# Attention: two places of two PSUM banks for the maxima, three single banks for the probabilities, one row tile on each

### What is the reference?

```
def _L0_attn_ref(x, Wq, bq, Wk, bk, Wv, bv, Wo, bo):
    ...
    q = (x @ Wq.T + bq).reshape(b, l, h, hd).transpose(0, 2, 1, 3)   # k and v likewise; l=1024, h=32, hd=16
    scores = jnp.einsum('bhqd,bhkd->bhqk', q, k) / math.sqrt(hd)
    causal = jnp.tril(jnp.ones((l, l), bool))
    scores = jnp.where(causal, scores, -jnp.inf)
    att = jax.nn.softmax(scores, axis=-1)
    out = jnp.einsum('bhqk,bhkd->bhqd', att, v)
    out = out.transpose(0, 2, 1, 3).reshape(b, l, d)
    return out @ Wo.T + bo

x = x + 0.5 * _L0_ffn_ref(_layernorm(x), ...)
x = x + _L0_attn_ref(_layernorm(x), Wq, bq, Wk, bk, Wv, bv, Wo, bo)
x = x + 0.5 * _L0_ffn_ref(_layernorm(x), ...)
```

### Which lines change?

- The maxima go through a ring of two places of two banks (banks 0 to 3), the exponentials through three single banks (4 to 6), and the output sums are in bank 7. Transposes have no bank of their own and take a turn in the maxima's ring.
- A step of the maxima now holds both pairs of one row tile e, and a step of the exponentials one bank. `round_of` issues in turn a matmul of the maxima on row tile e and one of the exponentials on row tile 1 - e. A unit has 20 rounds, 18 of them with maxima; it has 40 exponentials of at most 128x512 where it had 20 of at most 128x1024.
- The diagonal blocks are four steps of their own: four wide mask matmuls first, then eight score matmuls of 128 columns, and one reduction. A join takes the maximum over the kinds.
- Both parts of the negated maximum are made on VectorE. `values` is called for one key tile at a time, over more rounds, and three buffers of probabilities stand where four stood.

```diff
-PBUF = 4
+PBUF = 3
...
-FIRST = [(0, 3, (0,), 0, 512), (0, 3, (1,), 0, 512), (0, 2, (0,), 0, 384), (0, 2, (1,), 0, 384),
-         (0, 1, (0, 1), 0, 256), (0, 0, (0, 1), 0, 128)]
-TOP_JOBS = FIRST + [(1, q, (r,), 0, CH) for q in range(CT) for r in range(PAIRS)] + [
-    (1, q, pairs, CH, w) for _, q, pairs, _, w in FIRST]
-EXP_JOBS = [(s, pairs) for s, (c, kt) in enumerate(STEPS)
-            for pairs in (((0, 1),) if kt >= CT * c + 2 else ((0,), (1,)))]
-NJ = len(EXP_JOBS)
-assert len(TOP_JOBS) == NJ
-LAST_JOB = [max(i for i, (s, _) in enumerate(EXP_JOBS) if s == step) for step in range(NS)]
-DIAG_JOBS = [i for i, (s, _) in enumerate(EXP_JOBS) if s in DIAG]
-VALUES = {2: (10, 11), 5: (0, 1), 8: (2, 3), 11: (4, 5), 15: (6, 7), 19: (8, 9)}
+LOW = [("one", e, ((0, 3, 0, 384), (0, 1, 0, 128))) for e in range(2)]
+MID = [("one", e, ((0, 2, 0, 256), (1, 2, CH, 256))) for e in range(2)]
+FULL = [("one", e, ((1, q, 0, CH),)) for q in range(CT) for e in range(2)]
+HIGH = [("one", e, ((1, 3, CH, 384), (1, 1, CH, 128))) for e in range(2)]
+DIAGONAL = [[("diag", c, r) for r in range(PAIRS)] for c in range(2)]
+RING = (LOW + [("turn", 1)] + MID + DIAGONAL[0] + [("out", 1)] + FULL[0:2] + [("turn", 0)] + FULL[2:5] + [("out", 0)]
+        + FULL[5:8] + HIGH + DIAGONAL[1])
+FIRST = LOW + MID + DIAGONAL[0] + FULL[0:2] + [("turn", 0)] + FULL[2:8] + HIGH + DIAGONAL[1]
+LAST = [("turn", 1), ("out", 1), ("out", 0), ("out", 1)]
+JOIN_AT = {0: DIAGONAL[0][-1], 1: DIAGONAL[1][-1]}
+NR, NF = len(RING), len(FIRST)
+assert NR % 2 == 0 and NF % 2 == 1
+EXPS = []
+for _s, (_c, _kt) in enumerate(STEPS):
+    if _kt < CT * _c + 2:
+        EXPS += [(_s, e, (r,)) for e in (1, 0) for r in range(PAIRS)]
+    else:
+        EXPS += [(_s, e, (0, 1)) for e in (0, 1)]
+NE = len(EXPS)
+EXP_BANKS = 3
+assert NE % EXP_BANKS == 1 and NPACK == EXP_BANKS and NS % PBUF == 0
+LAST_EXP = [max(j for j, job in enumerate(EXPS) if job[0] == s) for s in range(NS)]
+ROUNDS = NE // 2
+BESIDE = {0: 0, 1: 1, 2: 3, 3: 4, 4: 5, 5: 6, 6: 8, 7: 9, 8: 11, 9: 12, 10: 13, 11: 15, 12: 16, 13: 17, 14: 18, 15: 19,
+          18: 20, 19: 21}
+AFTER = {1: 2, 5: 7, 7: 10, 10: 14}
+VALUES = {0: 10, 1: 11, 3: 0, 5: 1, 6: 2, 7: 3, 9: 4, 11: 5, 13: 6, 15: 7, 17: 8, 19: 9}
+assert sorted(list(BESIDE.values()) + list(AFTER.values())) == list(range(NR))
...
-        PLACES, O_BANK, TURN_BANK = 3, 6, 7
+        PLACES, EXP_BANK, O_BANK = 2, 4, 7
...
-        probs = sb("probs", [P, PBUF, PAIRS, 2, CH])
-        top = sb("top", [P, 4, HG * CT])
+        probs = sb("probs", [P, PBUF, 2, PAIRS, CH])
+        top = sb("top", [P, 5, HG * CT])
+        BELOW, DIAG_OF, BEFORE = (0, 3), (1, 2), 4
+        peak = sb("peak", [P, 2, HG * CT])
...
+        place_made, place_taken = events("place_made"), events("place_taken", ahead=PLACES)
+        peak_ok = [events(f"peak_ok{c}") for c in range(2)]
+        s_made, s_taken = events("s_made"), events("s_taken", ahead=EXP_BANKS)
+        neg_hi = events("neg_hi")
...
+        def place_of(n):
+            return n % PLACES
+        def first_place(n):
+            return (n + 1) % PLACES
+        def exp_bank(r, j):
+            return EXP_BANK + (r + j) % EXP_BANKS
...
             def exps(u, r, j):
-                s, pairs = EXP_JOBS[j]
+                s, e, pairs = EXPS[j]
                 w = step_width(s)
-                if pairs[0] == 0:
+                if j == 0 or EXPS[j - 1][0] != s:
                     act.wait_ge(*pv_made[u * NS + s - PBUF])
-                act.wait_ge(*s_made[u * NJ + j])
-                act.activation(probs[:, s % PBUF, pairs[0]:pairs[-1] + 1, :, 0:w].rearrange("p r e n -> p e r n"),
-                               heads_of(exp_place(r, j), pairs, w), ACT.Exp).then_inc(s_taken.sem, 1)
+                act.wait_ge(*s_made[u * NE + j])
+                act.activation(probs[:, s % PBUF, e, pairs[0]:pairs[-1] + 1, 0:w],
+                               ps[:, exp_bank(r, j), 0:len(pairs) * w].rearrange("p (r n) -> p r n", r=len(pairs)),
+                               ACT.Exp).then_inc(s_taken.sem, 1)
...
-            def negate(u, c):
-                act.wait_ge(*turned[2 * u + c])
-                act.wait_ge(*neg_in[c][u - 1])
-                act.activation(neg_top[:, c, 0, :], ps[0:HG * CT, TURN_BANK, 0:P], ACT.Copy,
-                               scale=-1.0).then_inc(neg_hi.sem, 1)
             def unit(u, r, i, first, last):
-                for j in range(NJ):
+                for j in range(NE):
                     exps(u, r, j)
-                    if j == 1:
-                        negate(u, 1)
-                    if j == 3 and not first:
+                    if j == 4 and not first:
                         take_out(u - 1, 1)
-                    if j == 9:
+                    if j == 16:
...
+                first_tile = top[:, BELOW[c], :].rearrange("p (n q) -> p n q", q=CT)[:, :, 0:1]
+                dve.memset(first_tile, FMIN).then_inc(o_clear.sem, 1)
...
+            def maxima(job, place):
+                banks = ps[:, 2 * place:2 * place + 2, :]
+                if job[0] == "diag":
+                    _, c, r = job
+                    dst = kinds(DIAG_OF[c], 1, 1)[:, :, r, 0, :]
+                    dve.tensor_reduce(dst, banks.rearrange("p e (q n) -> p e q n", n=P), AX.X,
+                                      ALU.max).then_inc(place_taken.sem, 1)
+                elif job in MID:
+                    _, e, parts = job
+                    dst = kinds(BELOW[0], BELOW[1] - BELOW[0], 2)[:, e, :, :, parts[0][1]]
+                    dve.tensor_reduce(dst, banks.rearrange("p r (c n) -> p r c n", c=2), AX.X,
+                                      ALU.max).then_inc(place_taken.sem, 1)
+                else:
+                    _, e, parts = job
+                    at = 0
+                    for c, q, a, w in parts:
+                        kind = BEFORE if a == 0 and c == 1 else BELOW[c]
+                        last = dve.tensor_reduce(kinds(kind, 1, 1)[:, e, :, 0, q], banks[:, :, at:at + w], AX.X, ALU.max)
+                        at += w
+                    last.then_inc(place_taken.sem, 1)
+            def join(n, c):
+                dve.wait_ge(*place_taken[n])
+                src = (top[:, 0:2, :], top[:, 2:5, :])[c]
+                dve.tensor_reduce(peak[:, c, :], src.rearrange("p k n -> p n k"), AX.X, ALU.max).then_inc(peak_ok[c].sem, 1)
+            def negate(u, c, place):
+                turned = ps[0:HG * CT, 2 * place, 0:P]
+                dve.wait_ge(*neg_in[c][u - 1])
+                dve.tensor_scalar(neg_top[:, c, 0, :], turned, -1.0, None, ALU.mult).then_inc(neg_hi.sem, 1)
                 dve.wait_ge(*neg_hi[2 * u + c])
-                dve.scalar_tensor_tensor(out=neg_top[:, c, 1, :], in0=ps[0:HG * CT, TURN_BANK, 0:P], scalar=-1.0,
+                dve.scalar_tensor_tensor(out=neg_top[:, c, 1, :], in0=turned, scalar=-1.0,
                                          in1=neg_top[:, c, 0, :].bitcast(F32), op0=ALU.mult,
-                                         op1=ALU.subtract).then_inc(neg_lo.sem, 1)
-            def rows_out(u, c):
-                dve.wait_ge(*o_made[2 * u + c])
-                banks = ps[:, TURN_BANK, :].rearrange("p (n v) -> p n v", v=32)
-                dve.reciprocal(inv[:, c, :].unsqueeze(2), banks[:, :, HD:VC]).then_inc(inv_ok.sem, 1)
+                                         op1=ALU.subtract).then_inc(place_taken.sem, 1)
...
+            def take(job, n, place, u, first):
+                dve.wait_ge(*place_made[n])
+                if job[0] == "turn":
+                    negate(u + (1 - job[1]), job[1], place)
+                elif job[0] == "out":
+                    if first and job[1] == 1:
+                        dve.wait_ge(*place_taken[n - 1])
+                        dve.sem_inc(place_taken.sem, 1)
+                    else:
+                        rows_out(u - job[1], job[1], place)
+                else:
+                    maxima(job, place)
+                    for c in range(2):
+                        if job == JOIN_AT[c]:
+                            join(n, c)
             def unit(u, r, i, first, last):
-                for j in range(NJ):
-                    if not last:
-                        maxima(u + 1, j, top_place(r, j))
-                    if j == 1:
-                        negate_rest(u, 1)
-                    if j == 7 and not first:
-                        rows_out(u - 1, 1)
-                    if j == 10 and not last:
-                        negate_rest(u + 1, 0)
-                    if j == 13:
-                        rows_out(u, 0)
-                if not last:
-                    join_top(u + 1)
-            for j in range(NJ):
-                maxima(0, j, first_place(j))
-                if j == 10:
-                    negate_rest(0, 0)
-            join_top(0)
+                for n, job in enumerate(LAST[0:-1] if last else RING):
+                    take(job, ring_at(u, n), place_of(n), u, first)
...
```

(203 more changed lines are left out.)

94 lines of the change are left out of this document (32 added, 62 removed).

### What did one profiled run look like?

The page is one execution under the profiler, slowest core; times in us unless marked ns, Lnnn a source line. Parts: engine busy times, 40 slices in busy tenths (PEclk is TensorE's granted clock), DMA queues, the critical chain, the costliest instruction groups (busy, mean ns, idle before and its releaser), DMA issues. The chain is left out here.

```text
span 980.9 us, 17439 instructions
## 1 busy us (share of the span) xinstructions
PE 852.4 (87%) x5968; PEld 516.5 (53%) x5968; DVE 597.1 (61%) x793; ACT 402.4 (41%) x535; POOL 201.8 (21%) x361
## 2 busy tenths in 40 slices
PE   6899999999788988888897988888888888599997
PEld 4778777877543343343343443344334333388886
DVE  4675557454486567757756666657667762256654
ACT  2323122121125555546644555546556567311121
POOL 5222333311010121121121121121112112133311
PEclk9999999999858799979969799979989999799999
DMA  9653452615845516615633624633753500624411
GB/s 288 187 130 142 120 183 69 185 59 137 228 61 63 70 24 86 84 33 64 88 44 47 84 44 51 89 50 41 88 67 48 63 14 11 161 61 128 106 65 43
DMA packets 105849, 88.39 MB, mean 90 GB/s; under 512 B 73868, under 2 KB 74892, under 8 KB 105788
## 3 DMA queue, kind: packets, MB, share of 16 engines
q1 hardware_dynamic: 105788, 87.51, 44.8%
HBM read 52.51 MB, written 34.34 MB: 89 GB/s over the span
## 5 line engine op out<-in xcount | busy, mean ns | idle before, releaser
L951 DVE TENSOR_REDUCE b_top<-ps 128x2 f32<-128x1024 f32 (+2 forms) x320 | 347.3, 1113 | 154.0 <-PE ps L1016 80.4
L911 ACT ACTIVATE b_probs<-ps 128x1024 f32<-128x1024 f32 (+1 forms) x320 | 298.9, 938 | 253.5 <-PE ps L1030 251.0
L897 POOL TENSOR_SCALAR_AFFINE_SELECT b_probs<-b_probs 128x256 f32<-128x256 f32 (+1 forms) x192 | 92.5, 482 | 483.8 <-ACT b_probs L911 483.3
L1030 PE MATMUL ps<-b_q_pack,b_k_pack 50*128 50x512 f32 (+1 forms) x480 | 100.0, 442 | 45.8 <-DVE b_top L951 43.7
L1044 PE MATMUL ps<-b_probs,b_v_pack 128*17 128x512 f32 (+1 forms) x960 | 110.2, 585 | 0.0
L1008 PE MATMUL ps<-b_k_pack,b_q_pack 48*128 48x512 f32 (+1 forms) x480 | 102.4, 431 | 5.0 <-issue 5.0
L1030 PEld LDWEIGHTS ps<-b_q_pack,b_k_pack 50*128 50x128 f32 x480 | 46.2, 204 | 78.6 <-DVE b_top L951 77.0
L1030 PE MATMUL ps<-early_q_pack,early_k_pack 50*128 50x512 f32 (+3 forms) x288 | 58.9, 441 | 26.6 <-DVE b_top L951 24.0
L1008 PEld LDWEIGHTS ps<-b_k_pack,b_q_pack 48*128 48x128 f32 x480 | 50.9, 209 | 58.1 <-issue 38.5
L1016 PE MATMUL ps<-hide,pick 64*128 64x128 bf16 (+1 forms) x1024 | 73.1, 227 | 0.0
L1008 PE MATMUL ps<-early_k_pack,early_q_pack 48*128 48x512 f32 (+3 forms) x288 | 64.7, 456 | 9.3 <-PEq L226 6.3
(11 more groups left out here) (121 smaller groups left out, 1144.6 us busy)
## 6 DMA issues: line engine op xcount, KB each, us to landing
q_scr<-a_parts SPq DMA_DIRECT2D x16, 512.0 KB, 4.4
k_scr<-a_parts SPq DMA_DIRECT2D x16, 512.0 KB, 2.8
b_q_pack<-q_scr SPq DMA_DIRECT2D x60, 128.0 KB, 5.6
b_k_pack<-k_scr SPq DMA_DIRECT2D x60, 128.0 KB, 5.8
early_q_pack<-q_scr SPq DMA_DIRECT2D x36, 128.0 KB, 5.5
early_k_pack<-k_scr SPq DMA_DIRECT2D x36, 128.0 KB, 5.7
v_scr<-a_v_tile SPq DMA_DIRECT2D x16, 272.0 KB, 5.3
a_x_in<-x SPq DMA_DIRECT2D x16, 256.0 KB, 2.7
```

Source lines behind the costliest of these rows:

```text
L897: pool.affine_select(out=diagonal, in_=diagonal, compare_op=ALU.is_ge, fill=0.0, base=0, pattern=[[0, 2 * len(pairs)], [1, P]], channel_mu ...
L911: act.activation(probs[:, s % PBUF, pairs[0]:pairs[-1] + 1, :, 0:w].rearrange("p r e n -> p e r n"), heads_of(exp_place(r, j), pairs, w), ...
L951: dve.tensor_reduce(dst, heads_of(place, pairs, w), AX.X, ALU.max).then_inc(top_taken.sem, 1)
L1030: mm = pe.matmul(ps[:, 2 * place + e, n * w:(n + 1) * w], k_pack[r][rows, pair, kt * P:(kt + 1) * P], q_pack[r][rows, c, pair, CH - w:CH], ...
```

### How long did it take before?

| | |
|---|---|
| time, median of 3 runs | 979.23 us (973.42 to 984.54) |
| the profiled execution's own time | 982.61 us |
| its span | 980.9 us |
| stage B, about | 326 to 884 us of the span |
| PE busy | 852.4 us (87%) |
| DVE busy | 597.1 us (61%) |
| ACT busy | 402.4 us (41%) |
| POOL busy | 201.8 us (21%) |

### What did the forecast say?

TensorE was taken to bound stage B (busy 474 of 558 us); about 29 us of work plus 3.5 us idle made a unit 32.5 us, 2.4 us less, 38 us over 16 units: 941 us, range 905 to 980.

### Faster or slower?

The changed kernel takes 926.04 us (median of 4 runs, 913.62 to 940.36) where the kernel before takes 976.75 us (973.42 to 984.54): ratio 0.94, interval 0.926 to 0.954. The ratios use only executions within 1.5% of the quickest of their kernel, which are two of the changed kernel's four here. A second set of runs gave 929.43 us against 980.81 us, ratio 0.950 (0.943 to 0.957). The traced execution of the first set (span 938.6 us) was the longest of its four, so a traced one of the second set (924.7 us) stands beside it.

A forecast was written before the change was run, and what follows sets the result against it.

The forecast's parts named there:

- separate rings remove TensorE's wait for the maxima: Stage B: exponentials' scores stop waiting for maxima one step back (50.6 us in 400); TensorE idle 5.2 to 3.5 us a unit.
- TensorE's work would fall by 0.7 us a unit: Stage B, TensorE: cheaper masks against dearer diagonal scores, work from 29.7 to about 29 us a unit.
- the 2.5 us forecast: Diagonal masks on TensorE: 64 narrow mask matmuls a unit become 16 wide ones, about 2.5 us less a unit.
- The 1.7 us for the diagonal's scores in small blocks: Diagonal steps on TensorE: scores in blocks of 128 add about 1.7 us a unit, an estimate.
- The rival: Stage B: row tiles no longer run together, released by different engines; 1.5 us a unit lost, about 1000 us; slower: chance 0.12.
- ScalarE's cost: Stage B: 20 more exponentials a unit at about 170 ns, 3.4 us; ScalarE from 18.9 to about 22 us, below TensorE.
- VectorE's cost: Stage B: both negated parts, a join and split reductions add about 1 us a unit on 21.8, below TensorE's 29.7.

### Why the prediction came true, and where its sum was wrong

**The main cause.** The kernel got 5 to 6% faster because TensorE waits less in the units that hold maxima and exponentials together, and because in these units it is granted 2.4 GHz for more of the time; the second is the larger part. In 14 units TensorE's stretch went from 494.4 us at a mean clock of 0.89 to 428.4 us at 1.00, 66 us less. Units of the same clock, two of before and one of after, differ by 1.5 us, which is 21 us in 14. Their rows give the stretch, its length, the busy time of PE, PEld, DVE, ACT and POOL, the clock, and the DMA's share and GB/s:

```profile
718.15:751.73 33.58, 28.72 (x272) 12.87 (x268) 23.57 (x28) 19.80 (x25) 5.79 (x13) 0.95 0.50 65
751.73:785.24 33.51, 28.72 (x273) 13.16 (x268) 23.61 (x27) 19.79 (x25) 5.79 (x13) 0.95 0.49 65
```

```profile
567.13:599.18 32.05, 28.80 (x244) 13.89 (x245) 24.16 (x33) 20.39 (x42) 6.39 (x16) 0.95 0.51 67
```

Three estimates bound that. If all work slowed with the clock, the stretch of before would take 494.4 x 0.89 = 440 us at full clock, which is a little low: for the changed kernel the same product gives 31.7 x 0.95 = 30.1 us a unit, where its units at full clock take 30.4 us. A straight line through the lengths and clocks of the 15 units before the last, in the kernel before, gives 32.0 us a unit, 448 us; with the units cut some 4 us earlier, at their first score matmul of the exponentials, the line gives 32.9 us, 461 us. So about 20 us of the 66 (12 to 32) would be there at equal clock, and about 46 us (34 to 54) are the clock.

How large this lever is, three edits of the changed kernel show that keep its score, mask and value products; the kernel unedited took 929.43 us beside them. With the score matmuls of the exponentials made to wait again for VectorE's step before, it took 1289.9 us: TensorE idled 6 us more a unit, and its clock in those units was 0.60. With values for two key tiles in a row it took 1069.05 us at 0.76, although idle time rose by 1.1 us a unit only. With the mask matmuls cut narrow again it took 954.83 us; a traced execution of 963.4 us had 0.94, and about half of what its 14 units lost (17 of 32 us) went with the clock.

**That separate rings remove TensorE's wait for the maxima: right.** The kernel before lost 62.3 us in 14 units to that wait; after, it is gone, the maxima's own scores wait 27.2 us for a free place, and idle time fell from 5.0 to 3.0 us a unit. The prediction said 5.2 to 3.5 us. Of the 28 us of idle time that went, 5.0 us were not this wait but three stops of TensorE, which went with the narrow masks (below).

**That TensorE's work would fall by 0.7 us a unit: wrong.** The masks did get cheaper, though less than the 2.5 us forecast: TensorE was busy with them for 61.6 us in 14 units before and 31.0 us after, but part of the 61.6 us was at the low clock, and one unit at full clock with narrow masks in the changed kernel took 31.0 us where one with wide masks takes 30.4 us. The 1.7 us for the diagonal's scores in small blocks was an estimate without a row, and no run separates it. At full clock a unit's busy time is 27.6 us after. Before, a mean clock of 0.89 means 22% of the time at the low level, some 109 us of which TensorE worked about 93; in full-clock work that is 47 us less than the 424 us measured, about 27 us a unit. By this estimate the work did not shrink; TensorE's busy time fell with the clock's rise.

**That the clock would stay out of it: the step that was missing.** The sum took durations of before as fixed, while 22% of the time behind them was at 1.2 GHz. The Trainium skill says on its page "TensorE: Matmul & The Clock Gate" (What's actually happening) that the gate is set by "how busy the PE has been recently", and by this rule less waiting keeps the clock up. In the units with maxima the traces of the changed kernel and its variants agree in direction: 3.0 us idle at 1.00, 4.1 at 0.76, 9.0 at 0.60. But time busy is not the whole of it: the kernel before idled 5.0 us a unit and kept 0.89.

**That the row tiles would stop working together: not where it was looked for, but in the last unit.** The rival feared a loss of 1.5 us in each unit. Undoing the crossing, so that a pair of matmuls of one kind fills both row tiles, left 14 units at 429.0 against 428.4 us. But the changed kernel's exponentials of one round share one row tile, and in the last unit no maxima fill the other. That unit went from 24.1 us (clock 1.00, TensorE busy for 19.35 us) to 42.4 us (clock 0.55, busy for 38.63 us). With useless matmuls added on the idle row tile it took 30.3 us at 0.94; with both row tiles in each round, 28.0 us at 1.00. The last unit's clock was low with one row tile in use and high with both, though TensorE was busy for 91% of the unit at 0.55 and for 80 and 84% of those at 1.00. That is against the Trainium skill's rule above if busy means a matmul in flight. Of the 18.3 us that this unit lost, 3.9 us stay at full clock with both row tiles in each round; they were not traced to a cause. On another point, the page "TensorEngine Tiling (Array Packing)" of the Trainium skill (Gotcha 1: PSUM Pressure) says that different row tiles write to different PSUM banks; matmuls side by side on the two row tiles do so in the kernel crossed and not crossed, and no run here shows the other case.

**ScalarE's cost: over-sized.** It was put at 3.4 us a unit for 20 more exponentials. ScalarE's busy time rose from 277.1 to 284.8 us in 14 units, 0.6 us each. In the same step ScalarE gave up its part of the negated maximum, 7.0 us in 14 units before:

```profile
L921 ACT ACTIVATE b_neg_top<-ps 16x128 fp32r<-16x128 f32 x28 | 7.0, 249 | 0.0
```

So the exponentials themselves cost about 1.0 us more a unit. The sum took two of 597 ns for one of 1024 ns, but two in a row overlap. The kernel before, then the changed one, from the timeline (start, duration of the group, count at the end):

```profile
514.00 1.02 ACT L911 ACTIVATE b_probs<-ps 128x1024 f32<-128x1024 f32 x1 [0.39 <-PE ps L1030]
```

```profile
521.24 1.08 ACT L934 ACTIVATE b_probs<-ps 128x512 f32<-128x512 f32 x2 [0.34 <-PE ps L1078]
```

VectorE's cost, put at 1 us, was 0.6 us (330.4 to 339.2 us in 14 units).

**The sum.** The forecast of 941 us counted 16 units at 2.4 us less, 38 us. In fact 14 units gave 66 us, 4.7 us each, and the last one took back 18 us, 14 of them with the low clock. So of the 56 us between the traced executions about 32 us are the clock's, gain less loss, and the rest is there without it. A missing gain by the clock and a missing loss by the clock stood against each other, and that they left the time inside the range is partly luck.

**What stays open.** What exactly drops the clock in units with maxima isn't settled. Idle time alone does not order the kernels (5.0 us at 0.89 before, 4.1 us at 0.76 with paired values after), and the same kernel showed 0.95 and 1.00 in two traces. One part can be read from the traces. In the kernel before, TensorE stood still three times after matmuls of values, for 1.0, 2.0 and 2.0 us, and each time the clock was low for some 10 us from about 2 us later:

```profile
538.46 0.50 PE L1008 MATMUL ps<-b_k_pack,b_q_pack 48*128 48x512 f32 x2 [2.00 <-issue]
```

```profile
431.00:441.00 10.00, 10.00 (x82) 4.99 (x80) 4.84 (x6) 4.90 (x7) 2.85 (x6) 0.50 0.31 59
540.30:550.30 10.00, 9.92 (x82) 5.37 (x82) 5.18 (x7) 4.91 (x8) 2.90 (x6) 0.50 0.16 44
646.10:656.10 10.00, 9.83 (x82) 5.38 (x82) 5.26 (x7) 5.00 (x8) 2.90 (x6) 0.50 0.16 45
```

These are 30 of its some 109 us at the low level; two other low stretches of 10 us followed no such stop. The two other kernels with narrow masks have three such stops too, 7.2 us in the changed kernel with narrow masks and 8.2 us in the old kernel with single values, and there too a low stretch begins with the end of each stop or soon after it; the changed kernel and its variants with wide masks have none. Why TensorE stops there the profile does not show. The separate rings and the single values were not shown to be enough one without the other: single values in the old rings gave 1036.17 us, 6% slower than before, and paired values in the new rings 1069.05 us, 9% slower, but the first edit brought a new wait of 16.7 us of its own, and a kernel with separate rings and nothing else was not run.

### What carries over to other kernels?

Read the granted clock of the stretch before summing durations, and put a term for it: where TensorE's clock is not at its full level, a microsecond of waiting taken away can bring several, and one added can cost as many (here 84 us of added idle time went with 340 us more). Where two kernels ran at different clocks, look for stretches of equal clock and compare those first. When a kernel packs two row tiles, look for stretches in which only one has work, as in the last unit here, and try to fill both there; the pairing of kinds in the middle of the kernel did not matter here. Two short instructions in a row on ScalarE are timed as a pair from a trace, not as twice the mean of one.

### What did the runs show of the hardware?

- The last unit, with single row tiles at work, ran at a mean clock of 0.55 although TensorE was busy for 91% of it; 28 added matmuls whose results nobody reads made it 12 us shorter (42.4 to 30.3 us).
- One more wait on TensorE, 6 us of idle time more in a unit, made the unit 24 us longer (30.6 to 54.9 us), at a clock of 0.60.
- Two exponentials of 128x512 back to back took 1.08 us, one of 128x1024 took 1.02 us, and the mean of one of 128x512 is 0.60 us.
- TensorE stopped three times for 1.0 to 2.9 us, without a releaser in the profile, in each of the three kernels with narrow masks, and in none of the others; a low stretch of the clock of 7 to 20 us began about the end of each stop, or within some 2 us of it.
- Mask matmuls of 512 and 256 columns (392 and 269 ns) cover four blocks each; those of 128 and 64 columns take 242 and 199 ns for one, partly at the low clock and side by side with others.
